# First and last batch on slot numbers of their own, in a four-layer graph network kernel

### Which function is being tuned?

```python
def reference(x, adj, nodemask, ...):
    # layer 0: x_tangent = artanh(|x|) * x / |x|; project(expmap0(adj @ x_tangent))
    x = _layernorm(x + _L0_gnn_ref(x, adj), axis=-1)
    # layer 1: 5 x { m = h @ weight[l]; agg = (adj != 0).T @ m; h = gru(agg, h) }; h * mask
    x = _layernorm(x + _L1_gnn_ref(x, adj, nodemask, weight, w_ih, w_hh, b_ih, b_hh), axis=-1)
    # layer 2: D^-1/2 adj D^-1/2 (x @ W.T + b)
    x = _layernorm(x + _L2_gnn_ref(x, adj, W, b), axis=-1)
    # layer 3: x + relu(adj @ ln(x) @ W_rel + b_rel + ln(x) @ W_root)
    x = _layernorm(x + _L3_gnn_ref(x, adj, W_rel, b_rel, W_root, gamma, beta), axis=-1)
    return x
```

### What does the change do?

`due` takes two more arguments: for one batch (`edge`) the slot is replaced by one of its own (`at_edge`). Pre work of batch 0 then uses the `HEAD_` constants, post work of batch 7 the `TAIL_` constants, and every other batch keeps its slots. The setup slots are numbered anew; the artanh series is now written at slot 5 on VectorE and its end at slot 6, ahead of the weights' scaling at slot 8 (before: scaling 4, series 7, end 9). The transposes of the mask and of layer 2's weights leave `SET_TURN` for a slot of their own (`SET_LATE`), with semaphores of their own. A one-column Tanh is added on ScalarE after the first batch's logarithm.

```diff
-SET_TURN = 5
-SET_ROWS = 6
-SET_SCALE = 4
-SET_SPLIT = 7
-SET_FOLD = 13
-SET_FOLDED = 16
+SET_TURN = 7
+SET_LATE = 11
+SET_ROWS = 10
+SET_SCALE = 8
+SET_SPLIT = 12
+SET_FOLD = 17
+SET_FOLDED = 18
 SET_END = 19
+
+HEAD_IN = 9
+HEAD_OFF = 10
+HEAD_DEG = 10
+HEAD_SQ = 0
+HEAD_NORM_MAX = 0
+HEAD_NORM = 1
+HEAD_ART_SERIES = 5
+HEAD_ART_LN = 9
+HEAD_ART_END = 6
+HEAD_XT = 9
+HEAD_MM = 10
+HEAD_SUPSQ = 11
+HEAD_BALL_MAX = 12
+HEAD_BALL_NORM = 12
+HEAD_BALL = 12
+HEAD_BALL_END = 13
+HEAD_V = 13
...
+HEAD_X1T = 18
+HEAD_PAIR = 14
+HEAD_DINV = 11
+TAIL_V2 = -2
...
+TAIL_X2 = 2
+TAIL_Z = 3
+TAIL_Y = 4
...
+TAIL_X3 = 7
+TAIL_X3T = 8
+TAIL_REL = 9
+TAIL_CONV = 10
+TAIL_V4 = 12
...
-        def due(b, t, first, ahead):
+        def due(b, t, first, ahead, edge, at_edge):
 
             for g in range(G):
                 if (first + g) % S == t:
                     batch = b + ahead - (first + g) // S
-                    if live(batch):
+                    if live(batch) and batch != edge:
                         yield batch, g
+                if S * (edge - ahead) + at_edge + g == S * b + t:
+                    yield edge, g
+
+        def pre(b, t, first, head):
+
+            return due(b, t, first, 1, 0, head)
+
+        def post(b, t, first, tail):
+
+            return due(b, t, first, -1, NB - 1, tail)
...
-                for p in due_batch(b, t, PRE_ART_LN, 1):
+                for p in pre_batch(b, t, PRE_ART_LN, HEAD_ART_LN):
                     ge(act, art_step, ART_STEPS * p + 7)
                     act.activation(art[:, 11], art[:, 7], ACT.Ln).then_inc(art_ln_done, 1)
+                    if p == 0:
+                        act.activation(act_junk[:, 0, 0:1], half16[:, 0, 0:1], ACT.Tanh)
...
+                if t == SET_LATE:
                     pe.wait_ge(s_w[5], 16)
-                    turn(p_zg[0], lambda k: mask_n[:, :], 1).then_inc(s_set_pe, 1)
+                    turn(p_zg[0], lambda k: mask_n[:, :], 1)
                     pe.wait_ge(s_w[6], 16)
-                    pe.wait_ge(s_set_act, SET_MASK)
-                    turn(p_zg[0][:, P:2 * P], lambda k: w2_n[:, :], 1).then_inc(s_set_pe, 1)
+                    turn(p_zg[0][:, P:2 * P], lambda k: w2_n[:, :], 1).then_inc(s_late_ps, 1)
                 if t == SET_ROWS:
-                    pe.wait_ge(s_set_act, SET_W2)
+                    pe.wait_ge(s_set_act, 3)
```

More of the change, by code:

```diff
@@ L96 @@
 N_LEAD = 0
-SET_TURN = 5
-SET_ROWS = 6
-SET_SCALE = 4
-SET_SPLIT = 7
-SET_FOLD = 13
-SET_FOLDED = 16
-SET_END = 19
+SET_TURN = 7
[5 more added lines that the diff above has]
+SET_FOLDED = 18
+SET_END = 19
+HEAD_IN = 9
[15 more added lines that the diff above has]
+HEAD_V = 13
+HEAD_V_BN = 14
+HEAD_LN = 14
+HEAD_LN_POW = 15
+HEAD_X1 = 16
+HEAD_X1_HI = 17
+HEAD_X1_LO = 17
+HEAD_X1T = 18
+HEAD_PAIR = 14
+HEAD_DINV = 11
+TAIL_V2 = -2
+TAIL_V2_BN = -2
+TAIL_LN2 = -1
+TAIL_LN2_POW = 0
+TAIL_X2 = 2
+TAIL_Z = 3
+TAIL_Y = 4
+TAIL_Y_BN = 4
+TAIL_LN3 = 4
+TAIL_LN3_POW = 5
+TAIL_X3 = 7
[3 more added lines that the diff above has]
+TAIL_V4 = 12
+TAIL_V4_BN = 12
+TAIL_LN4 = 13
+TAIL_LN4_POW = 14
+TAIL_OUT = 14
 ART_STEPS = 18
@@ L258, in ge @@
         def ge(eng, s, value):
-            if not isinstance(value, int) or value > 0:
+            if value > 0:
                 eng.wait_ge(s, value)
         def live(batch):
-            return not isinstance(batch, int) or 0 <= batch < NB
-        def due(b, t, first, ahead):
+            return 0 <= batch < NB
+        def due(b, t, first, ahead, edge, at_edge):
             for g in range(G):
@@ L270, in due, with pre_batch @@
                     batch = b + ahead - (first + g) // S
-                    if live(batch):
+                    if live(batch) and batch != edge:
                         yield batch, g
-        def due_batch(b, t, first, ahead):
-            batch = b + ahead - first // S
-            return [batch] if first % S == t and live(batch) else []
+                if S * (edge - ahead) + at_edge + g == S * b + t:
[4 more added lines that the diff above has]
+            return due(b, t, first, -1, NB - 1, tail)
+        def pre_batch(b, t, first, head):
+            return [p for p, g in pre(b, t, first, head) if g == 0]
         def earlier(b, t, back):
@@ L325, in aggregate_stats @@
         def aggregate_stats(dve, st, mv, i, g, st_done, used, done):
-            free, there = (v if isinstance(v, int) else dve.compute_val(v) for v in (i + 1 - G, i + 1))
+            free, there = i + 1 - G, i + 1
             ge(dve, s_const, CONSTS)
@@ L381, in slot @@
                 if t == 5 and live(b):
[L382 to L383 removed]
+                    at, read = b * BG, G * b
+                    ge(sp, s_mask_turned, 1)
                     ge(sp, v2_done, read)
@@ L386, in slot @@
                     for g in range(G):
-                        x1_there, = counts(G * b + g + 1)
+                        x1_there = G * b + g + 1
                         ge(sp, x1_ready, x1_there)
                         sp.dma_start(x1_post[:, g], x1_pre[:, g]).then_inc(x1_post_in[g], 16)
-                for p, g in due(b, t, PRE_PAIR, 1):
-                    split, = counts(G * p + g + 1)
-                    ge(sp, s_set_act, SET_MASK)
+                for p, g in pre(b, t, PRE_PAIR, HEAD_PAIR):
+                    split = G * p + g + 1
                     ge(sp, n_first_lo, split)
@@ L408, in slot @@
                     g = t - ADJ_MOVE
-                    read, there = counts(G * (b - 1) + g + 1, G * b + g + 1)
+                    read, there = G * (b - 1) + g + 1, G * b + g + 1
                     ge(sp, conv_ps, read)
@@ L412, in slot @@
                     sp.dma_start(adjT_post[:, g], adjT_pre[:, g]).then_inc(adjT_post_in[g], 16)
-                for q, g in due(b, t, POST_OUT + 1, -1):
-                    at, rows = counts(q * BG + C * g, G * q + g + 1)
+                for q, g in post(b, t, POST_OUT + 1, TAIL_OUT + 1):
+                    at, rows = q * BG + C * g, G * q + g + 1
                     ge(sp, out_ready, rows)
@@ L444, in slot @@
                     pool.tensor_tensor(d_s[:, u % 2], h_old[:, u % G], c_s[:, u % 2], ALU.subtract).then_inc(d_ready, 1)
-                for p, g in due(b, t, PRE_OFF, 1):
+                for p, g in pre(b, t, PRE_OFF, HEAD_OFF):
                     ge(pool, adj_loaded[g], 16 * (p + 1))
@@ L449, in slot @@
                         .then_inc(adj_off_done, 1)
-                for p, g in due(b, t, PRE_NORM, 1):
+                for p, g in pre(b, t, PRE_NORM, HEAD_NORM):
                     part = slice(C * g, C * g + C)
@@ L453, in slot @@
                     pool.tensor_tensor(art[:, 1, part], art[:, 0, part], half16[:, 0, part], ALU.pow).then_inc(art_norm, 1)
-                for q, g in due(b, t, POST_LN3_POW, -1):
+                for q, g in post(b, t, POST_LN3_POW, TAIL_LN3_POW):
                     part = slice(C * g, C * g + C)
@@ L470, in slot @@
                         .then_inc(ln3_back, 1)
-                for q, g in due(b, t, POST_LN2_POW, -1):
+                for q, g in post(b, t, POST_LN2_POW, TAIL_LN2_POW):
                     part = slice(C * g, C * g + C)
@@ L489, in slot @@
                         .then_inc(ln2_ready, 1)
-                for p, g in due(b, t, PRE_XT, 1):
+                for p, g in pre(b, t, PRE_XT, HEAD_XT):
                     ge(pool, art_step, ART_STEPS * (p + 1))
@@ L494, in slot @@
                         .then_inc(x_tan_ready, 1)
-                for p, g in due(b, t, PRE_X1_LO, 1):
+                for p, g in pre(b, t, PRE_X1_LO, HEAD_X1_LO):
                     ge(pool, n_first_hi, G * p + g + 1)
@@ L498, in slot @@
                         .then_inc(n_first_lo, 1)
-                for p, g in due(b, t, PRE_LN_POW, 1):
+                for p, g in pre(b, t, PRE_LN_POW, HEAD_LN_POW):
                     part = slice(C * g, C * g + C)
@@ L510, in slot @@
                         .then_inc(ln1_ready, 1)
-                for p, g in due(b, t, PRE_BALL_NORM, 1):
+                for p, g in pre(b, t, PRE_BALL_NORM, HEAD_BALL_NORM):
                     part = slice(C * g, C * g + C)
@@ L515, in slot @@
                         .then_inc(ball_norm, 1)
-                for q, g in due(b, t, POST_LN4_POW, -1):
+                for q, g in post(b, t, POST_LN4_POW, TAIL_LN4_POW):
                     part = slice(C * g, C * g + C)
@@ L527, in slot @@
                             .then_inc(hl_ready, 1)
-                for p, g in due(b, t, PRE_DINV, 1):
+                for p, g in pre(b, t, PRE_DINV, HEAD_DINV):
                     part = slice(C * g, C * g + C)
@@ L581, in slot @@
                         .then_inc(r_ready, 1)
-                for p, g in due(b, t, PRE_X1_HI, 1):
+                for p, g in pre(b, t, PRE_X1_HI, HEAD_X1_HI):
                     ge(act, x1_ready, G * p + g + 1)
@@ L599, in slot @@
                     last.then_inc(sumsq_done, 1)
-                for p, g in due(b, t, PRE_X1, 1):
```

(102 more changed lines are left out.)

55 lines of the change are left out of this document (27 added, 28 removed).

### Where does the old version spend its time?

The page is one execution under the profiler, slowest core; times in us unless marked ns, Lnnn a source line. Parts: engine busy times, 40 slices in busy tenths (PEclk is TensorE's granted clock), DMA queues, the critical chain, the costliest instruction groups (busy, mean ns, idle before and its releaser), DMA issues.

```text
span 1071.1 us, 20957 instructions
## 1 busy us (share of the span) xinstructions
PE 967.8 (90%) x6252; PEld 608.0 (57%) x6252; DVE 858.5 (80%) x2742; ACT 877.7 (82%) x1993; POOL 786.2 (73%) x1070
## 2 busy tenths in 40 slices
PE   3588999999899999999899999999899998999965
PEld 1444545576556755566455755666455764666455
DVE  2656688978988889878988889879889789868665
ACT  3687889888998789888898889987898888976643
POOL 2566797958886897958978698858978688865462
PEclk9679999999999999999999999999999999999968
DMA  5054333324633345234533345233553242234201
GB/s 120 11 118 98 91 80 90 90 51 98 129 51 80 80 92 120 62 74 100 110 69 80 70 101 127 41 88 92 100 97 81 56 103 50 50 78 101 59 1 40
DMA packets 233536, 86.44 MB, mean 81 GB/s; under 512 B 173905, under 2 KB 225233, under 8 KB 233425
## 3 DMA queue, kind: packets, MB, share of 16 engines
q1 hardware_dynamic: 231968, 84.38, 35.9%
q10 hardware_dynamic: 1456, 0.72, 0.3%
HBM read 17.90 MB, written 8.39 MB: 25 GB/s over the span
## 4 chain that ended last, share of the span: by engine, by line
PE 40%; POOL 20%; DVE 19%; issue 9%; ACT 8%; DMA 2%; SPq 1%; DVEq 0%; POOLq 0%; ACTq 0%
POOL hs_st L526 5%; POOL d_s L444 5%; DVE res L848 3%; PE p_b L1020 3%; PE p_b L1021 3%; PE p_a L1042 3%; DVE h_st L792 3%; DVE p_z L788 3%; PE p_agg L984 3%; POOL deg_pre L532 3%; PE p_a L897 3%; PE p_n L963 3%; DVE st L725 2%; PE p_r L967 2%; PE p_r L964 2%
## 5 line engine op out<-in xcount | busy, mean ns | idle before, releaser
L526 POOL TENSOR_TENSOR hs_st<-h_st,hs_st 128x512 f16<-128x512 f32 x128 | 149.4, 1167 | 163.3 <-ACT hs_st L631 163.3
L778 DVE SCALAR_TENSOR_TENSOR p_n<-p_n,bias_hn,r_s 128x512 f32<-128x512 f32 x160 | 120.9, 756 | 118.6 <-ACT r_s L580 118.5
L444 POOL TENSOR_TENSOR d_s<-h_st,c_s 128x512 f32<-128x512 f32 x128 | 162.5, 1270 | 31.0 <-ACT c_s L651 30.9
L580 ACT ACTIVATE r_s<-p_r,bias_rz,down 128x512 f32<-128x512 f32 x160 | 124.8, 780 | 6.5 <-PE p_r L967 6.3
L626 ACT ACTIVATE p_z<-p_z,bias_rz,down 128x512 f32<-128x512 f32 x160 | 119.6, 748 | 11.3 <-PE p_z L967 9.9
L651 ACT ACTIVATE c_s<-p_n,bi,down 128x512 f32<-128x512 f32 x160 | 123.8, 774 | 0.3 <-PE p_n L967 0.3
L631 ACT ACTIVATE hs_st<-h_st 128x512 f16<-128x512 f32 x128 | 80.1, 626 | 48.6 <-DVE h_st L792 48.5
L788 DVE TENSOR_TENSOR p_z<-p_z,d_s 128x512 f32<-128x512 f32 x160 | 110.5, 691 | 6.0 <-POOL d_s L444 4.8
L792 DVE TENSOR_TENSOR h_st<-p_z,c_s 128x512 f32<-128x512 f32 x160 | 110.7, 692 | 5.5
L782 DVE TENSOR_TENSOR agg_lo<-p_agg,agg_hi 128x512 f16<-128x512 f32 x160 | 109.2, 683 | 4.2 <-ACT agg_hi L587 2.0
L573 ACT ACTIVATE res<-res,ln 128x128 f32<-128x128 f32 x256 | 105.4, 493 | 8.6 <-POOL ln L488 4.9
(11 more groups left out here) (206 smaller groups left out, 2906.7 us busy)
## 6 DMA issues: line engine op xcount, KB each, us to landing
x_in<-in_x_dram SPq DMA_DIRECT2D x32, 256.0 KB, 3.5
adj_in<-in_adj_dram SPq DMA_DIRECT2D x32, 256.0 KB, 2.9
x_post<-x_pre SPq DMA_DIRECT2D x32, 256.0 KB, 2.5
adjT_post<-adjT_pre SPq DMA_DIRECT2D x32, 256.0 KB, 2.6
out_dram<-v SPq DMA_DIRECT2D x32, 256.0 KB, 2.5
n_st<-hs_st SPq DMA_TRANSPOSE x128, 3.1
hs_first<-n_first SPq DMA_TRANSPOSE x32, 3.7
res<-in_L_gnn_weight_dram ACTq DMA_DIRECT2D x1, 320.0 KB, 5.5
```

The lines of the kernel that those rows point to most:

```text
L444: pool.tensor_tensor(d_s[:, u % 2], h_old[:, u % G], c_s[:, u % 2], ALU.subtract).then_inc(d_ready, 1)
L526: pool.tensor_tensor(hs_st[:, u % G, 1], h_st[:, u % G], hs_st[:, u % G, 0], ALU.subtract)\
L580: act.activation(r_s[:, t % 2], p_r[:, :], ACT.Sigmoid, bias=bias_rz[:, 0:1], scale=down[:, 0:1])\
L778: dve.scalar_tensor_tensor(out=p_n[t % 2][:, :], in0=p_n[t % 2][:, :], scalar=bias_hn[:, 0:1], in1=r_s[:, t % 2], op0=ALU.add, op1=ALU.mul ...
```

### How long did it take before?

| what | value |
|---|---|
| median of 3 executions | 1073.83 us (1072.92 to 1073.98) |
| the profiled execution | 1072.79 us, span 1071.1 us |
| TensorE (PE) busy | 967.8 us, 90% |
| VectorE (DVE) busy | 858.5 us, 80% |
| ScalarE (ACT) busy | 877.7 us, 82% |
| GpSimd (POOL) busy | 786.2 us, 73% |

### Faster or slower?

The edit saved 1.2% of the run time.

The changed kernel takes 1059.82 us (median of 4, 1059.33 to 1060.97), the kernel before 1073.43 us in the same comparison. The ratio is 0.9875, 95% interval 0.9862 to 0.9888: 13.6 us or 1.25% faster. The forecast was 1060.3 us, range 1055.5 to 1066.

The account below looks back on a forecast made before the run. The prediction took the head before the GRU as a chain of queues, with GpSimd limiting its later part, and expected the saving to reach the end almost whole: 1073.8 - 14 + 0.5 = about 1060.3 us, range 1055.5 to 1066.

Parts of the forecast that it names:

- The likeliest term: Head before the GRU: first eviction near 47 to 49 us against 61.65, 13 to 15 us saved; 14 in the sum.
- The head is a chain of queues: Start to first eviction: TensorE waits for the mask, the artanh series sits behind the scaling; reordering saves 13 to 15 us.
- only the wait: TensorE's wait in the head: moving mask and layer 2's weights away from the weights' products frees 3.9 us.
- Two of four support products fit into the wait: Head, TensorE: scale ready near 16 us, two support products run before the scaling ends near 24 us.
- GpSimd limits the rest of the head: Head from near 25 us: some 20 GpSimd operations, about 21 us; third group's norm near 44, first eviction 47 to 49.
- The tail brings 0 to 1 us: Tail: relative order on each engine hardly changes; counted as 0 to 1 us.
- Batch 1's loads may hold ScalarE for 0 to 2 us: Batch 1's loads queue behind the paired transposes and may hold ScalarE for 0 to 2 us.

### Why was the prediction right in its time, and wrong in one step?

**The time: right.** Forecast 1060.3 us, measured 1059.82. The likeliest term was 14 us from the head; 12.6 us came from there and 0.9 us from the tail.

**The head is a chain of queues, and waiting entries block what stands behind them: right.** The main cause of the 13.6 us is that the GRU starts 12.57 us earlier (first eviction at 48.99 us for 61.56), because work that was ready early is no longer queued behind the preparation of the weights. Three pieces make that up, by builds that add them one after another:

- Mask and layer 2's weights turned late, nothing else: first eviction at 56.5 us, 5.1 us earlier (1067.92 us beside 1073.07). The forecast said 3.9 us. TensorE no longer stands still for the mask's DMA until 13.98 us: the products of the weights start 3.65 us earlier and run closer together, 5.0 us for 5.6. The rest goes with the clock: TensorE was granted 0.81 for 0.50 in 30 to 36 us, and the lead of the support products (the adjacency times the scaled inputs, one per group) grew from 4.2 us at the first to 5.4 at the fourth. The forecast had only the wait.
- The artanh series in front of the scaling as well, with TensorE's order left alone: 55.0 us, another 1.5 us (1065.38 us beside 1073.07). The series is VectorE's work for the scale of the inputs. The inputs' scale was ready at 17.27 us, but the support products stood behind splits of the weights (into high and low 16-bit parts) that waited for the weights' scaling.
- The remaining slots of the head, mainly the support products ahead of those splits: 48.99 us, another 6.0 us. With only the splits moved two slots forward in the changed kernel, 5.7 us of that is lost again (54.7 us). What the added Tanh, which moves a table load of 1.28 us off the way, is worth inside this part was not tried alone.

Neither the early series nor TensorE's new order is worth much by itself. With the series alone put back behind the scaling the changed kernel takes 1071.93 us beside 1073.07, first eviction at 61.7 us: nearly the whole gain is gone, and the head is 5.2 us later than with the mask moved alone. The support products then wait 10.24 us at the front of TensorE's queue, and the splits behind them begin at 36.78 us instead of 23.53.

**Two of four support products fit into the wait: right.** They start at 17.62 and 20.86 us, and the scaling ends at 23.48 (forecast near 24); the scale was ready at 15.08 (forecast near 16).

**GpSimd limits the rest of the head: the step that failed.** The prediction added up some 20 operations, about 21 us, from 25 us on, because GpSimd had been busy for 11.68 of 12.00 us before the GRU in the kernel before. The sum hit the first eviction (forecast 47 to 49, measured 48.99) and the third group's norm (near 44, measured 44.20), but that is luck: 25 and 21 us make 46 and not 44, GpSimd's work from 24.70 to 44.20 us was 16.20 us, and with four of its powers of 1.0 us moved out of the stretch the first eviction came only 1.2 us earlier, at 47.8 us. GpSimd did set the pace from 24.70 to 28.90 us, where it had no gap; there one of the four powers gave 0.95 us. Behind that, what holds the start is first a chain of round trips. In the changed kernel's trace (the chain that ended last, start, duration, what) one group's way looks like this:

```profile
38.41 1.08 POOL ball L565
...
39.51 0.20 ACT ball L688
39.72 0.39 ACT v_hi L618
...
40.13 0.56 DVE v_lo L772
40.69 0.10 DVE ball L803
...
41.08 1.14 DVE v L893 x4
42.22 0.79 DVE st L778 x4
```

GpSimd's 1.08 us is one link; ScalarE and VectorE follow with the weights' splits written between the links (`v_hi`, `v_lo`). From 40.13 us on the chain stays on VectorE, which is busy for 7.40 of the 7.79 us up to the first aggregate's product, and the last links are preparation of the weights once more:

```profile
44.47 0.47 DVE u_lo L772
...
46.79 0.28 DVE w2T L758
47.07 0.39 DVE w_cat L759
47.46 0.20 DVE w2T L763
47.66 0.21 DVE w_cat L766
...
47.92 1.05 PE p_agg L1029 x8
48.97 0.02 issue
48.99 0.60 ACT agg_hi L638
```

That product's own inputs were there at 43.76 us (the states' low part, from GpSimd) and 44.04 us (the links, the adjacency as zeros and ones, from VectorE). But TensorE's queue had the fold ahead of it (two products that work layer norm parameters into later weights): it stood for 6.95 us until the last split's low part (`u_lo`) let them start at 44.99 us, and then waited for their last result, `w_cat`. So about 3.9 us lie between the aggregate's inputs and its product, and GpSimd is not what ended them. With the four powers moved it is the same picture, 1.2 us earlier (`w_cat` 46.49, product 46.76). What other slots for the fold would give was not tried. A full engine in the kernel before was no proof of a full engine after the queues were reordered.

**The tail brings 0 to 1 us: right in size; that its order hardly matters fits the traces and is not shown.** It was 0.88 us shorter. Two other kernels with the new tail slots needed 54.48 and 54.51 us, the kernel before 54.42, and the changed one 53.54; the shorter tails are those with a granted clock of 0.77 and 0.78, the longer ones have 0.72 to 0.75. The run with the old tail slots put back took 1060.55 us beside 1073.07, too close to tell a difference below 1 us. Why the clock fell later in the changed kernel stays open.

**Batch 1's loads may hold ScalarE for 0 to 2 us: they did not.** From the first eviction to the last candidate's activation the two kernels need 955.12 and 955.27 us, where the forecast had put in 0.5 us.

**TensorE's clock** was no term of the sum and belongs to the cause. In the changed kernel TensorE was busy for all of the 5 us from 12 to 17 us with the weights' products and for 4.74 of the 7.00 us from 17 to 24 us, its granted clock stayed at 1.00 up to 30 us, and a group's support product took 1.06 us. With the series behind the scaling it was busy for only 1.12 of the 7.00 us from 17 to 24 us, the clock in 24 to 30 us was 0.50 (1.2 of 2.4 GHz), and the product took 2.08 us. The Trainium skill, page "TensorE: Matmul & The Clock Gate", section "Part 1: The HAM clock gate", says that the array's clock is halved or full according to how busy the engine has been lately. Both traces agree with it.

### What carries over to other kernels?

In a start-up phase, list for each engine what stands in its queue behind the first long wait and which of it is already ready. An input made early gains little until its consumer also stands ahead of that wait, and a consumer moved ahead without its input blocks what stands behind it: here the early input alone gave 1.5 us, together with the new order of the head 7.5, and the new order without the early input cost 5.2. And treat an engine's fullness in the old schedule as a bound to be tested, by taking some of its work away, before a sum is built on it.

### What did the runs show of the hardware that was not expected?

The order of queues also set TensorE's clock. The same eight passes took 1.06 us when they followed busy work and 2.08 us when they followed a 10.24 us wait, and the groups' loop went from 3.3 us a round (the first two rounds) to 4.7. So a late start cost more than its lateness: the support products began 10.7 us later (28.36 for 17.62), the fourth of them and the first eviction came 12.7 us later. In the tail the same instructions took 53.3 to 54.5 us, the shorter times with the clock at 0.77 to 0.78.

Small steps of the artanh series on VectorE, on a 128x16 tile, were slow (one took 1.23 us, a later pair 1.22 us) while GpSimd worked on the adjacency (12.20 to 14.69 us), in the build with the mask moved and the series early, and took 0.18 and 0.22 us in the changed kernel, where GpSimd was idle then. The scale of the inputs came 2.2 us later (17.27 for 15.08). The two go together in these traces; no run changes GpSimd's work alone.
